# A gated graph network on one core: differences on VectorE, normalising on ScalarE, rows turned by squares and DMA

**Profile.** How to read it: one execution, slowest core, us unless ns; L and a number is a source line. 1 busy time by engine, 2 the same in 40 slices (tenths; PEclk the granted TensorE clock), 3 DMA queues, 4 the chain that set the end, 5 groups by cost and what they waited for, 6 DMA issues and landing times.

```text
span 296.4 us, 5207 instructions
## 1 busy us (share of the span) xinstructions
PE 284.1 (96%) x1541; PEld 238.1 (80%) x1541; DVE 238.8 (81%) x466; ACT 170.9 (58%) x292; POOL 216.5 (73%) x169
## 2 busy tenths in 40 slices
PE   7989899999999999999999999999999999999992
PEld 6767678887888888887888888888888878888881
DVE  3999759699797979889797988979799977355365
ACT  3664557654655654665565566566456656664761
POOL 2599588785796977869597877968687697774671
PEclk9999999999999999999999999999999999999998
DMA  8351002003120302112030201203010100100103
GB/s 218 79 169 42 0 1 73 0 3 106 35 74 0 106 3 64 42 35 71 0 106 0 88 18 35 71 0 106 0 35 1 37 0 0 38 0 1 38 0 106
DMA packets 27359, 13.37 MB, mean 45 GB/s; under 512 B 1616, under 2 KB 27344, under 8 KB 27344
## 3 DMA queue, kind: packets, MB, share of 16 engines
q1 hardware_dynamic: 26544, 12.79, 15.1%
q10 hardware_dynamic: 800, 0.39, 0.5%
HBM read 8.98 MB, written 4.19 MB: 44 GB/s over the span
## 4 chain that ended last, share of the span: by engine, by line
PE 78%; DVE 11%; issue 5%; POOL 2%; DMA 2%; ACT 1%; SPq 0%; DVEq 0%; POOLq 0%
PE ps_g L772 12%; PE ps_r L779 7%; PE ps_r L780 7%; PE ps_r L781 7%; PE ps_t L725 6%; PE ps_z L781 6%; PE ps_z L780 6%; PE ps_z L779 6%; PE ps_hn L779 4%; PE ps_in L779 3%; PE ps_in L780 3%; PE ps_in L781 3%; PE ps_hn L781 3%; PE ps_hn L780 3%; DVE relu_nat L557 3%
## 5 line engine op out<-in xcount | busy, mean ns | idle before, releaser
L322 POOL TENSOR_TENSOR zd<-h,n 128x512 f32<-128x512 f32 x46 | 60.5, 1315 | 33.2 <-ACT n L458 33.2
L458 ACT ACTIVATE n<-rh,bi 128x512 f32<-128x512 f32 x47 | 34.1, 725 | 77.4 <-DVE rh L594 77.4
L588 DVE SCALAR_TENSOR_TENSOR rh<-ps_hn,bh,r 128x512 f32<-128x512 f32 x48 | 35.8, 745 | 42.9 <-issue 38.8
L329 POOL TENSOR_TENSOR zd<-z,zd 128x512 f32<-128x512 f32 x47 | 63.0, 1339 | 5.9 <-ACT z L440 0.2
L335 POOL TENSOR_TENSOR h_lo<-h,h_hi 128x512 fp32r<-128x512 f32 x30 | 41.5, 1382 | 2.9 <-ACT h_hi L471 2.9
L312 POOL TENSOR_TENSOR h<-h_hi,h_lo 128x512 f32<-128x512 f32 x16 | 26.0, 1630 | 22.1 <-DVE h_lo L574 22.1
L434 ACT ACTIVATE r<-ps_r,b_rz 128x512 f32<-128x512 f32 x48 | 32.9, 685 | 15.2 <-PE ps_r L781 15.2
L772 PEld LDWEIGHTS ps_g<-mask_all,nat 128*128 128x128 f32 x256 | 33.5, 191 | 2.8
L594 DVE TENSOR_TENSOR rh<-ps_in,rh 128x512 f32<-128x512 f32 x47 | 32.1, 683 | 3.7 <-PE ps_in L781 3.1
L601 DVE TENSOR_TENSOR h<-n,zd 128x512 f32<-128x512 f32 x45 | 35.0, 778 | 0.0
L772 PE MATMUL ps_g<-mask_all,nat 128*128 128x128 f32 (+1 forms) x256 | 33.7, 274 | 0.0
(11 more groups left out here) (114 smaller groups left out, 673.1 us busy)
## 6 DMA issues: line engine op xcount, KB each, us to landing
x_all<-in_x_dram SPq DMA_DIRECT2D x16, 256.0 KB, 2.9
adj_raw<-in_adj_dram SPq DMA_DIRECT2D x16, 256.0 KB, 3.3
out_dram<-out_rows SPq DMA_DIRECT2D x15, 256.0 KB, 2.3
out_dram<-relu_nat SPq DMA_DIRECT2D x1, 256.0 KB, 2.3
whh_nat<-in_L_gnn_w_hh_dram ACTq DMA_DIRECT2D x1, 192.0 KB, 3.6
w_nat<-in_L_gnn_weight_dram SPq DMA_DIRECT2D x1, 192.0 KB, 4.0
wih_nat<-in_L_gnn_w_ih_dram ACTq DMA_DIRECT2D x1, 192.0 KB, 5.0
bi<-in_L_gnn_b_ih_dram SPq DMA_DIRECT2D x1, 1.5 KB, 4.9
```

The lines of the kernel that those rows point to most:

```text
L322: pool.tensor_tensor(zd[st.ring][:, :], state(st.l, st)[:, :], n_sb[st.ring][:, :], ALU.subtract) \
L329: pool.tensor_tensor(zd[st.ring][:, :], z_sb[st.ring][:, :], zd[st.ring][:, :], ALU.mult) \
L458: act.activation(n_sb[st.ring][:, :], rh[st.ring][:, :], ACT.Tanh, bias=bi[:, 2:3]).then_inc(n_done[st.l], 1)
L588: dve.scalar_tensor_tensor(out=rh[st.ring][:, :], in0=ps_hn[:, :], scalar=bh[:, 2:3], in1=r_sb[st.ring][:, :], op0=ALU.add, op1=ALU.mult). ...
```

**Timings so far.**

- time, median of 3 runs: 298.78 us (298.54 to 299.06)
- profiled execution, span: 296.4 us
- TensorE busy: 284.1 us (96%), clock full
- VectorE busy: 238.8 us (81%)
- GpSimd busy: 216.5 us (73%)
- ScalarE busy: 170.9 us (58%)
- DMA: 27,359 packets, 13.37 MB, 45 GB/s

**Task.**

```python
def gru_cell(inp, h):
    i_r, i_z, i_n = split(inp @ w_ih.T + b_ih)
    h_r, h_z, h_n = split(h @ w_hh.T + b_hh)
    r = sigmoid(i_r + h_r)
    z = sigmoid(i_z + h_z)
    n = tanh(i_n + r * h_n)
    return (1.0 - z) * n + z * h

h = relu(layernorm(x))                       # over the features, eps 1e-5
for i in range(3):
    m = h @ weight[i]
    h = gru_cell(einsum('bst,bsd->btd', A, m), h)   # A = (adj != 0)
return x + h
```

**Change tried.** The tanh goes to two PSUM banks, and VectorE does both the difference and the new state from there. Of groups 3 to 15, ScalarE normalises in one activation for each graph (scale and bias), and the first state node by feature is turned: VectorE transposes squares of 32 x 32, the tile is written to DRAM, and four transfers read it back with the squares in their new places. The output of groups 0 to 12 leaves in the same way: VectorE squares, GpSimd adds x, which four transfers have loaded in the same layout, and four transfers store. TensorE keeps one bank for its other transposes. The diff, cut to its core:

```diff
+    TURNED = 3
+    STATISTICS, NORMALISE, SQUARES, TAKE = 8, 6, 4, 2
+    THIRD = {STATISTICS: 1, NORMALISE: 2, SQUARES: 3, TAKE: 4}
+    STORE_SQUARES = 4
...
+    x_blocks = x.rearrange("g (j a) (i b) -> i a g j b", a=SQ, b=SQ)
+    out_blocks = out.rearrange("g (j a) (i b) -> i a g j b", a=SQ, b=SQ)
+    bounce = [nc.dram_tensor(f"bounce{p}", (P, COLS), f32, kind="Internal").ap() for p in range(2)]
+    bounce_by_quadrant = [d.rearrange("(j b) (g i a) -> i b g j a", b=SQ, g=PER, a=SQ) for d in bounce]
...
-        ps_t = [bank("ps_t0"), bank("ps_t1")]
-        ps_out, ps_g, ps_hn, ps_r, ps_in, ps_z = (bank(f"ps_{b}") for b in ("out", "g", "hn", "r", "in", "z"))
+        ps_n = [bank("ps_n0"), bank("ps_n1")]
+        ps_t, ps_g, ps_hn, ps_r, ps_in, ps_z = (bank(f"ps_{b}") for b in ("t", "g", "hn", "r", "in", "z"))
...
             def store(g, p):
-                sp.wait_ge(out_ready, g + 1)
-                store_rows(g, p)
+                sp.wait_ge(squares_ready, g + 1)
+                for i in range(QUADS):
+                    sp.dma_start(out_blocks[i][:, bass.ts(g, PER), :, :], quadrant(x_squares[p], i)).then_inc(stored[p], 16)
+            def transfer(g, p, count):
+                sp.wait_ge(relu_squares_made, g - 2)
+                sp.dma_start(bounce[p][:, :], relu_squares[p][:, :]).then_inc(bounce_written[p], 16)
+                sp.wait_ge(bounce_written[p], 16 * count)
+                for i in range(QUADS):
+                    sp.dma_start(quadrant(h[0][p], i), bounce_by_quadrant[p][i]).then_inc(h0_loaded[p], 16)
...
+            with sp.Fori(0, (LOADS - PROLOGUE) // 2) as it:
+                for p in range(2):
+                    g = 2 * it + (PROLOGUE + p)
+                    load_after(g, p)
+                    transfer(g, p, it + (3 + p))
+                    again_squares(2 * it + (PROLOGUE - 5 + p), 1 - p, it + (1 + p))
+                    store(2 * it + (PROLOGUE - 6 + p), p)
...
@@ GpSimd
-            def first_state(st):
-            def difference(st):
+            def transferred_lo(st):
+                pool.wait_ge(h_hi_done[0], st.g + 1)
+                pool.tensor_tensor(h_lo[0][st.parity][:, :], h[0][st.parity][:, :],
+                                   h_hi[0][st.parity][:, :].bitcast(f32), ALU.subtract).then_inc(h_lo_done[0], 1)
+            def residual(st):
+                pool.wait_ge(h_squares_made, st.g + 1)
+                pool.wait_ge(x_squares_loaded[st.parity], 16 * QUADS * (st.pair + 1))
+                pool.tensor_tensor(x_squares[st.parity][:, :], h_squares[st.parity][:, :], x_squares[st.parity][:, :],
+                                   ALU.add).then_inc(squares_ready, 1)
@@ ScalarE
+            def normalise(st, half):
...
+                for b in range(half * PER // 2, (half + 1) * PER // 2):
+                    ins = act.activation(relu_nat[st.parity][:, b * D:(b + 1) * D],
+                                         x_all[:, bass.ds(st.g * COLS + b * D, D)], ACT.Relu,
+                                         bias=minus_mean[st.parity][:, b:b + 1], scale=rstd[st.parity][:, b:b + 1])
+            def transferred_hi(st):
+                act.wait_ge(h0_loaded[st.parity], 16 * QUADS * transfers(st))
+                act.wait_ge(z_made[0], st.g - 1)
+                act.copy(h_hi[0][st.parity][:, :], h[0][st.parity][:, :]).then_inc(h_hi_done[0], 1)
...
-                act.activation(n_sb[st.ring][:, :], rh[st.ring][:, :], ACT.Tanh, bias=bi[:, 2:3]).then_inc(n_done[st.l], 1)
+                act.activation(ps_n[st.n % 2][:, :], rh[st.ring][:, :], ACT.Tanh, bias=bi[:, 2:3]).then_inc(n_done[st.l], 1)
...
+                for st in first_steps(s, it, NORMALISE):
+                    normalise(st, 0)
+                for st in first_steps(s, it, TAKE):
+                    transferred_hi(st)
                 for st in gates(s, it):
                     reset_gate(st)
@@ VectorE
+            def square_rows(st):
...
+                dve.transpose(relu_squares[st.parity][:, :], relu_nat[st.parity][:, :]).then_inc(relu_squares_made, 1)
+            def difference(st):
...
+                dve.tensor_tensor(zd[st.ring][:, :], state(st.l, st)[:, :], ps_n[st.n % 2][:, :], ALU.subtract) \
+                    .then_inc(diff_done[st.l], 1)
+            def square_state(st):
...
+                dve.transpose(h_squares[st.parity][:, :], h[L][st.parity][:, :]).then_inc(h_squares_made, 1)
...
-                for st in first_steps(s, it, 3, 3):
-                    centre(st)
-                    scale(st)
+                for st in first_steps(s, it, NORMALISE):
+                    shift(st)
+                for st in first_steps(s, it, SQUARES):
+                    square_rows(st)
+                for st in leaving(s, it):
+                    square_state(st)
+                for st in gates(s - 1, it):
+                    if st.n != FINAL.n:
+                        difference(st)
                 for st in gates(s, it):
                     reset_product(st)
@@ TensorE
-                transpose4(ps_t[st.n % 2], src).then_inc(transposed[st.l], 1)
+                transpose4(ps_t, src).then_inc(transposed[st.l], 1)
...
-                    elif st.l == L - 1 and s != FINAL.n:
+                    elif st.n == FINAL.n - 1:
                         transpose_out(st)
```

More of the change, by code:

```diff
@@ L48, in transpose_slot, with by_transfer @@
         return max(n - 2, made + 2)
+    def by_transfer(n):
+        return order[n][0] == 0 and order[n][1] >= TURNED
     def aggregate_slot(n):
         return max(transpose_slot(n) if order[n][0] else 0, n - 1)
+    STATISTICS, NORMALISE, SQUARES, TAKE = 8, 6, 4, 2
+    THIRD = {STATISTICS: 1, NORMALISE: 2, SQUARES: 3, TAKE: 4}
+    STORE_SQUARES = 4
     FIRST = 3 * L + 2
@@ L79, in gnn_residual_kernel @@
         adj_raw = [sb(f"adj_raw{p}", [P, PER, N], i32) for p in range(2)]
-        out_rows = [sb(f"out_rows{p}", [P, PER, D]) for p in range(2)]
+        out_rows = [sb(f"out_rows{p}", [P, COLS]) for p in range(2)]
+        x_squares = [sb(f"x_squares{p}", [P, COLS]) for p in range(2)]
+        h_squares = [sb(f"h_squares{p}", [P, COLS]) for p in range(2)]
         ident = sb("ident", [P, P])
@@ L101, in gnn_residual_kernel @@
         relu_nat = [sb(f"relu_nat{p}", [P, COLS]) for p in range(2)]
+        relu_squares = [sb(f"relu_squares{p}", [P, COLS]) for p in range(2)]
         nat = [sb(f"nat{k}", [P, COLS]) for k in range(RING)]
@@ L181, in prepared, with turned_before, stage_slot, first_steps @@
             slot_of = transpose_slot if stage == "transpose" else aggregate_slot
[L182 to L192, removed]
+            return [Step(n, it) for n in range(max(s - 3, 0), min(s + 6, STEPS)) if slot_of(n) == s and time(n) == when
+                    and not (stage == "transpose" and by_transfer(n))]
+        turns = [st.n for s in range(STEPS) for when in ("own", "early", "late")
+                 for st in prepared(s, 0, "transpose", when)]
+        def turned_before(st):
+            k = turns.index(st.n)
+            return Step(turns[k - 1], st.it) if k else None
+        def stage_slot(g, lead):
+            n = at[(0, g)]
+            if g == TURNED:
+                return THIRD[lead]
+            if lead == STATISTICS:
+                return max(n - lead, THIRD[lead] + 1)
+            return n - lead + (g == F and lead in (SQUARES, TAKE))
+        def first_steps(s, it, lead):
+            return [Step(at[(0, g)], it) for g in range(TURNED, GROUPS) if stage_slot(g, lead) == s]
+        def transfers(st):
+            return st.pair - 1 + st.parity
         def run_slots(eng, slot):
@@ L212, in gates, with leaving @@
             return [Step(s, it)] if 0 <= s < STEPS else []
-        def soon(st):
-            return not st.in_loop and any(user.l == st.l + 1 and user.g0 == st.g0
-                                          for user in prepared(st.n + 2, 0, "transpose", "early"))
+        def leaving(s, it):
+            return [st for st in gates(s - STORE_SQUARES, it) if st.l == L - 1 and st.n < FINAL.n - 2]
         FINAL = Step(STEPS - 1, 0)
@@ L225, in gnn_residual_kernel @@
         final_rows = relu_nat[0]
-        EARLY = [Step(at[(0, g)], 0) for g in range(3)]
-        V_MADE = {0: 1, 3: 2}
+        EARLY = [Step(at[(0, g)], 0) for g in range(TURNED)]
+        V_MADE = {1: 1, 3: 2}
         V_TAKEN = {2: 1, 4: 2}
@@ L273, in _ @@
                 sp.dma_start(bh[:, :], b_hh.rearrange("(c p) -> p c", p=P)).then_inc(b_loaded, 16)
-            for g in range(STORES_BEHIND):
+            PROLOGUE, LOADS = 8, GROUPS - 2
+            for g in range(PROLOGUE):
                 load_after(g, g % 2)
-            with sp.Fori(0, (GROUPS - 2 - STORES_BEHIND) // 2) as it:
-                for p in range(2):
[L278 to L281, removed]
+                if g >= TURNED:
+                    transfer(g, g % 2, (g - 1) // 2)
+                if g in (1, 2):
+                    load_squares(g - 1, g - 1)
+                if g == 7:
```

(129 more changed lines are left out.)

127 lines of the change are left out of this document (80 added, 47 removed).

**Forecast.** TensorE was taken to bound the kernel: 26 blocks at 0.43 us, 11.2 us, leave its queue, giving 287.6 us; with 2 us given back for delays, it predicted 289.5 us, between 286.5 and 296.

**Outcome.** The kernel now needs 2.7% less time.

The changed kernel takes 290.78 us (289.83 to 291.32, 4 runs) against 298.74 us (298.54 to 299.06, 4 runs). The ratio is 0.9731, with a 95% interval of 0.9711 to 0.9751: 8.0 us faster. The profiled execution has a span of 288.0 us, 8.4 us less than before.

What follows compares the result with a forecast made beforehand.

Steps and rivals of the forecast that it cites:

- TensorE bounds the kernel where the change acts.: In a 60 us stretch TensorE is busy 59.72 us, VectorE 53.82, GpSimd 45.19; what leaves TensorE's queue should leave the time.
- A block costs 0.43 us, 26 blocks 11.2 us.: On TensorE, two blocks of four transposes leave each of 13 groups; reset-gate starts 5.96 against 5.53 us apart price one.
- As long as VectorE keeps up: Condition on the gain: VectorE's work per three steps goes from 15.3 to about 14.2 us in 16.2, close to full, not bound.
- I give back 2 us for waits now and then; start and end keep their shape.: Allowance of 2 us for steps delayed by a group's statistics and by VectorE waiting for GpSimd's multiplication; start and end unchanged.
- If ScalarE waits for turned rows, 19.5 us come back.: Rival: ScalarE's wait ahead of the reset gate exceeds slack by 1.5 us in 13 groups, about 307 us; slower given 0.12.
- 2.05 us of added VectorE work: Per group, VectorE gains three differences, priced like the residual with one operand in PSUM, 2.05 us together.

**Why the prediction came out right, and which steps missed.**

The prediction was 289.5 us, within 286.5 to 296; the kernel took 290.8 us instead of 298.7 us. The main cause of the gain is that 26 blocks of four transposes left TensorE's queue: with 26 such blocks put back into the changed kernel, and nothing else, it took 300.56 us, 9.8 us more, which is more than the whole gain. The gain counts only because the other engines were rearranged with it: with the blocks alone left out of the old kernel (which then computes neither the first states from group 3 on nor the output rows up to group 12) it took 293.74 us, 5.2 us less than the old one.

Below, start, middle and end are cut at the 8th and the 42nd start of the reset gate on TensorE, in the profiled execution of each kernel.

1. "TensorE bounds the kernel where the change acts." This held. After the change TensorE is busy for 183.06 us of the 183.06 us of the middle.

2. "A block costs 0.43 us, 26 blocks 11.2 us." The price held: in the kernel with the blocks put back the middle grew by 9.1 us for 21 blocks, 0.43 us each, and the end by 1.7 us for four. Three steps without a wait shrank from 17.02 us to 16.16 us, as forecast; with its waits the old middle took 17.31 us for three steps on average. The one block that falls into the start cost nothing there.

3. "As long as VectorE keeps up", and its load of 14.2 us in each 16.2 us of three steps. The side was right; the sum was mis-sized, and it is the wrong measure. The load is 142.12 us of 183.06, which is 12.5 us in 16.16, because operations that wait behind GpSimd became short again: the addition of epsilon on 128 x 4 numbers fell from a mean of 725 ns to 171, the new state from 778 to 682, masks from 1174 and 794 to 427 and 564. And the load does not decide. With VectorE's load raised by 29.7 us in passes spread over the slots the kernel took 292.98 us, 2.2 us more, 1.7 us of it in the middle. With centring and scaling back on VectorE, in one slot of each group, it took 297.97 us, 7.2 us more, 5.1 us of it in the middle, with less VectorE time there (164.02 against 167.48 us). What decides is how much VectorE has to do from one reset product (the reset gate times the hidden candidate) to the next, since TensorE's hidden candidate of the next step waits for it. Where that is about 5.1 us in every slot, as in the kernel with the spread passes, few steps wait; with centring and scaling back it is 6.3 us in one slot of three, and in the old kernel without the blocks 6.7 us. In that last kernel TensorE starts the hidden candidate late in 17 of the 34 steps of the middle, each time 0.14 or 0.15 us after the end of the reset product, and the middle is 8.3 us longer than that of the changed kernel.

4. "I give back 2 us for waits now and then; start and end keep their shape." This step failed. The middle gave back nothing: it gained 13.1 us, 2.8 us more than its 24 blocks, because 7 of its steps had waited for the reset product in the old kernel and one does now. The start lost 5.1 us, and the end kept its shape (0.4 us). In the start two products of the weights went from the bank of the output transposes to the only bank left for transposes, and TensorE waited 3.1 us for one. A second wait, 2.15 us, was for the low part of the first turned state, which stood in GpSimd's queue behind a product that waited 3.20 us for VectorE; it was followed by a spell at the lower granted clock (0.91 over 40 to 60 us). With the two products in an idle tanh bank, made and taken a slot earlier, the kernel took 287.83 us, 3.0 us less; by the profiled executions 2.0 of the 5.1 us came back, and the cause of the other 3.1 us stays open. The shared bank could be read from one line of the code before any run: the banks of the three products of weights were `[ps_z, ps_out, ps_out]` and became `[ps_z, ps_t, ps_t]`. The two misses, +2.8 us and -5.1 us, leave -2.3 us, close to the 2 us given back for another reason: that the forecast lies only 1.3 us off is in part luck.

5. "If ScalarE waits for turned rows, 19.5 us come back." It did not happen. The changed kernel lands a quarter of a turned tile in a median of 2.5 us, and ScalarE's waits for turned rows come to 0.2 us over all 13 groups. GpSimd waits 11.4 us in 8 waits for rows of x in squares, ahead of the output addition. This cost little: VectorE waits for GpSimd's next product only 0.9 us in 2 waits.

6. Moving the difference to VectorE was in the forecast only as 2.05 us of added VectorE work. It was essential in the new order: with tanh in SBUF and the difference on GpSimd again the kernel took 314.53 us. Difference and product are then two passes of 1.3 us in a row on GpSimd, the new state that waits for them is itself held up (1134 ns instead of 682), and TensorE waits 11.4 us for the reset products behind it.

**What to carry to other kernels.**

Price what leaves the bounding engine from the spacing of its steps, as here, and then check the start apart: a changed list of banks or buffers shows up there first. For an engine that runs near full beside the bounding one, do not add up its load over a whole group; add it up from one result for which the bounding engine waits to the next, and compare the largest of these sums with the step. A part that is taken off the bounding engine can be worth less than half of its price until the longest such stretch is cut (5.2 us of 11.2 here), and when a chain is made longer the order of the queues around it has to be looked at again.

**What the runs showed of the hardware.**

Some VectorE operations are held while GpSimd runs, and others are not. From the kernel with the difference on GpSimd, VectorE and then GpSimd:

```profile
153.60 0.84 DVE L657 TENSOR_SCALAR var_eps<-mean_var 128x4 f32<-128x4 f32 x1
```

```profile
153.15 1.28 POOL L406 TENSOR_TENSOR zd<-z,zd 128x512 f32<-128x512 f32 x1
```

The addition on 128 x 4 numbers starts 0.45 us into the product on GpSimd and ends with it, at 154.4 us; alone it takes 171 ns. The Trainium skill, "SBUF — State Buffer", section "SBUF: two separate sides", says that the port pair that VectorE and GpSimd share is an exclusive lock held for a whole instruction, so that the loser blocks fully; the trace agrees, 840 ns against 171 ns.

Held in this way in these traces were the addition of epsilon, the masks (0.43 us alone, up to 1.50 us), the scaling and the new state when both of their tiles lie in SBUF (0.68 us alone, up to 1.72 and 1.83 us). Not held, though GpSimd ran beside them, were the operations with an operand in PSUM (0.68 to 0.69 us for the new state from there), the statistics (0.86 us for four) and the squares passes: of a whole 128 x 512 float32 tile they took 702 and 704 ns on average, about as long as an operation with one PSUM operand (685 ns).

Small packets were cheap enough here. Before, 26,544 packets took 15.1% of 16 engines over 296.4 us, 27 ns each; after, 103,920 took 36.8% over 288.0 us, 16 ns each. This is a mean over a mix: about 84,000 of the packets after are under 512 B, and before only 1,616 were. The four strided reads of a turned tile, 64 KB each, land in a median of 2.5 us.
